# Moving a halo wait and one half of a PSUM copy in the projection stage of a convolution and FFN kernel

## The chip, the cores and the metric

The kernel runs on one core of a Trainium2 chip. The metric is the device time of one execution in microseconds. Three executions of the kernel before took 846.94, 847.69 and 848.04 us; the median is 847.69.

## The reference

The input x has 4 sequences of 2048 tokens with 256 channels. With xn the layer norm of x, the result is x plus an attention-like part plus a feed-forward part:

```python
proj = xn @ in_proj_w + in_proj_b
v = proj[..., :d]
for i in range(2):
    ctrl = proj[..., (i + 1) * d:(i + 2) * d]
    v = fft_conv(v, implicit_filter(i))                 # a long convolution
    xc = conv3(ctrl, conv_w[i]) + conv_b[i]             # 3 taps, depthwise
    v = v * (xc * sigmoid(xc @ gate_w[i] + gate_b[i]))  # gated control
attn = v @ out_proj_w + out_proj_b
ffn = bitlinear(relu(bitlinear(xn) + low_rank(xn)) ** 2)
out = x + attn + ffn
```

What matters here is the gated control: a convolution of three taps along the tokens, channel by channel, then a matrix product of its result, a sigmoid, and a product.

## The kernel before

The kernel has a setup stage, a projection stage (`project_stage`, line 520) and a mixing stage. The change lies in the projection stage alone. The tokens are cut into 16 chunks of 512, and the 2 x 256 control channels into four groups c = 0 to 3 of 128, one per 128 partitions. Groups 0 and 1 belong to order 0, groups 2 and 3 to order 1.

The stage is a software pipeline. Each engine runs through steps s = -1, 0, ..., 16 in an order written out by hand, and semaphores tie the engines together. In step s, `front` is the work on chunk s, `ahead` the preparation of chunk s+1 and s+2, and `back` the gated control of chunk s-1. All three are on from step 1 to step 14; step 15 has no chunk ahead, step 16 is back work alone. A batch has four chunks, so at s a multiple of 4 a sequence starts.

TensorE, in a step (lines 882 to 961): control projection of chunk s, one group c after the other, into the PSUM tile `pc` (6 matmuls a group, as every product is split into three of a high and a low part); the V projection into `pn`; `gates(0)`, the gate product of order 0 for chunk s-1, which waits for `xc_split` of groups 0 and 1; the transposes of chunk s+1; `gates(1)`, which waits for groups 2 and 3; then, after `gc_done` and `v_stored`, the transposes of the gated control into `pn`.

ScalarE (lines 792 to 873): `control(c)` copies a group of `pc` with its bias into the buffer `ctrl`; `first_tap(c)` computes tap 0 of the three into `xc`; `high(c)` writes the high part of `xc`; `sigmoid(c)`; the high part of the next chunk (line 862); `store_V(parity)`, two copies of V from `pn` into the tile `V` for even or odd blocks of 64 tokens (`to_V`, line 587; its instructions carry line 832); the copy of the gated control (line 872).

VectorE (lines 673 to 785): `halo(c)` copies the edge column between the chunks' buffers, which a tap at the chunk's edge reads; `tap(c, 1)` and `tap(c, 2)` add the other two taps (line 705); `low(c)` is the residual of `xc` behind its high part (line 711) and signals `xc_split`; `gated(c)` multiplies with the sigmoid (line 738); `next_low` is the residual of the next chunk (line 734); `statistics` is the layer norm's mean and variance, on which GpSimd's normalisation (line 508) waits.

A tap reads 512 of a buffer's 514 columns. Tap 0 needs only the column at the side that the chunk before filled, tap 2 the one at the other side. So before, `first_tap(c)` waits for the halo of the step before and `tap(c, 2)` for the halo of this step. SP's queue issues the loads of x, the stores of the split chunk and the store of the gated control of order 1 (line 649), for which `first_tap(2)` of the next step waits by `gc2_saved`.

Of the kernel before, what the change touches and what calls it, by code (L numbers as in the profile page):

```python
# [519 lines left out]
def project_stage(nc, x, xnT_hbm, gc2_hbm, ident, bv_row, V, GC1, Wv, Win, Wgate, eps, xt, x_loaded, xn_ready, norm, taps, bias_in, gc2_saved, xn, xcs, load_ahead, stored, weights_stored, store_weights, Wvs, peaks, flag, first_done, tail):  # L520
    with ExitStack() as ctx:
# [146 lines left out]
        def _(dve):  # L668
# [4 lines left out]
            def step(s, s0):  # L673
# [26 lines left out]
                def tap(c, k_, before, done):  # L700
                    if back:
                        if k_ == 2:
                            dve.wait_ge(halo_done, 4 * s + c + 1)
                        dve.wait_ge(before, 4 * s - 4 + c + 1)
                        dve.scalar_tensor_tensor(out=mixed(c), in0=tapped(ctrl[1 - par], c, k_), scalar=kw[:, c, k_:k_ + 1],  # L705
                                                 in1=mixed(c), op0=ALU.mult, op1=ALU.add).then_inc(done, 1)
# [48 lines left out]
                if s0 >= 0:  # L755

                    tap(0, 1, tap0_done, tap1_done)
                    halo(0)
                    tap(1, 1, tap0_done, tap1_done)
                    tap(0, 2, tap1_done, xc_ready)  # L760
                    halo(1)
                    tap(1, 2, tap1_done, xc_ready)
                    halo(2)
                    low(0)
                    halo(3)
                    low(1)
                    tap(2, 1, tap0_done, tap1_done)
# [5 lines left out]
                if s0 == 0:  # L773
                    next_low()
                    statistics(dve, 2, 2)
                if back:
                    gated(0)
                    gated(1)
# [10 lines left out]
        def _(act):  # L789
            act.wait_ge(bias_in, 16 * 11)  # L790

            def step(s, s0):
# [9 lines left out]
                def first_tap(c):  # L802

                    if back:
                        act.wait_ge(halo_done, 4 * s - 4 + c + 1)
# [22 lines left out]
                def store_V(parity):  # L828
                    act.wait_ge(v_mm, s + 1)
                    if s0 == 0:  # L830
                        act.wait_ge(stored, 16 * STORES)
                    to_V(lambda out, rows: act.activation(out, rows, ACT.Copy), act, s, s0, parity)

# [3 lines left out]
                control(0)  # L837
                first_tap(1)
                control(1)
                control(2)  # L840
                if back:
                    act.wait_ge(gate_mm, 4 * s)
# [3 lines left out]
                control(3)  # L846
                high(1)
                if back:
                    act.wait_ge(gc2_saved, 16 * s)
                first_tap(2)  # L850
                first_tap(3)
                if front and back:
                    store_V(1)
                high(2)
                high(3)
                if back:
                    sigmoid(0)
                    sigmoid(1)
# [4 lines left out]
                if s0 == 0:  # L863
                    store_V(1)
                if front:
                    store_V(0)
# [818 lines left out]
```

## Time and profile before

| | |
|---|---|
| median of three executions | 847.69 us |
| the profiled execution, its own time | 846.94 us |
| its span, first to last instruction | 845.3 us |
| TensorE busy | 815.8 us, 97% |
| weight loads busy (beside the matmuls) | 687.2 us, 81% |
| VectorE busy | 604.0 us, 71% |
| ScalarE busy | 516.3 us, 61% |
| GpSimd (POOL) busy | 194.9 us, 23% |
| mean granted clock of TensorE | 0.995 |

In the profile PE is TensorE, PEld its weight loads, DVE VectorE, ACT ScalarE, POOL GpSimd, and SPq the queue of SyncE. A granted clock of 1.00 is 2.4 GHz, 0.50 is 1.2 GHz. "idle before <- X" in square brackets is how long the engine waited before the instruction and for whom. A matmul's end is modelled, so matmuls in a row overlap in the list. The projection stage lies between about 47 and 310 us.

### The profile page before, as it was taken

How to read it: one execution, taken by the hardware profiler on the slowest of the kernel's cores; microseconds unless marked ns; L12 is line 12 of the kernel's file. 1: busy time of each engine (PE TensorE's matmuls, PEld its weight loads, DVE VectorE, ACT ScalarE, POOL GpSimd, SP SyncE). 2: the span in 40 equal slices, each digit the busy share in tenths (PEclk: the TensorE clock that was granted, in tenths of full speed). 3: DMA queues.
4: the chain of work that ended last, by engine and by line, in shares of the span. 5: the costliest groups of instructions: out<-in, count | busy, mean ns of one | idle time of the engine just before them, and what ended most of it. 6: DMA issues, size and time to landing. Idle time of an engine off the chain costs nothing.

```text
span 845.3 us, 24922 instructions
## 1 busy us (share of the span) xinstructions
PE 815.8 (97%) x9280; PEld 687.2 (81%) x9281; DVE 604.0 (71%) x992; ACT 516.3 (61%) x848; POOL 194.9 (23%) x235
## 2 busy tenths in 40 slices
PE   8799999999999978999999999999999999999997
PEld 3488888888888757888888888888888888888997
DVE  7979999999989755565565556566655666567887
ACT  6979989989989855455555555444444445443221
POOL 4945565565565000100000011000000000000000
PEclk9999999999999999999999999999999999999999
DMA  8863523432531568677868788658978887952895
GB/s 227 242 229 108 188 104 102 180 115 99 174 125 74 161 204 183 156 182 156 204 149 180 155 199 202 150 130 192 204 151 180 183 181 132 213 106 50 238 322 191
DMA packets 90541, 141.99 MB, mean 168 GB/s; under 512 B 12845, under 2 KB 70590, under 8 KB 89470
## 3 DMA queue, kind: packets, MB, share of 16 engines
q1 hardware_dynamic: 72846, 101.80, 50.0%
q0 software_dynamic: 7728, 28.05, 10.3%
q10 hardware_dynamic: 9920, 11.54, 4.2%
q8 instruction: 26, 0.43, 0.2%
q14 instruction: 21, 0.17, 0.1%
HBM read 97.39 MB, written 43.97 MB: 167 GB/s over the span
## 4 chain that ended last, share of the span: by engine, by line
PE 54%; DVE 5%; issue 4%; DVEq 0%
PE pp L1436 15%; PE py L1455 14%; PE pf L1405 13%; PE pf L1411 3%; PE py L1492 2%; PE py L1423 2%; DVE pp L1196 1%; DVE GC L1206 1%; PE pp L467 1%; PE pp L469 1%; PE pp L468 1%; DVE xb L1206 1%; PE pf L467 1%; PE pf L469 1%; PE pf L468 1%
## 5 line engine op out<-in xcount | busy, mean ns | idle before, releaser
L1340 ACT ACTIVATE r_hi<-r 128x512 fp32r<-128x512 f32 x128 | 80.8, 631 | 125.7 <-DVE r L1211 125.7
L1455 PEld LDWEIGHTS py<-vwin,lead 64*64 64x64 f32 x5120 | 133.0, 133 | 24.4 <-issue 24.4
L1335 ACT ACTIVATE r<-pf,fscale 128x512 f32<-128x512 f32 x128 | 88.0, 688 | 102.4 <-PE pf L1411 101.4
L1455 PE MATMUL py<-vwin,lead 64*64 64x128 f32 (+4 forms) x5120 | 147.0, 265 | 0.7 <-issue 0.7
L1405 PE MATMUL pf<-tokens,split_a 128*128 (+1 forms) x512 | 139.5, 394 | 0.3 <-issue 0.3
L1436 PE MATMUL pp<-wproj,r_hi 128*128 128x256 f32 x512 | 134.7, 296 | 4.6 <-DVE GC L1206 1.8
L1216 DVE TENSOR_TENSOR r_lo<-r,r_hi 128x512 fp32r<-128x512 f32 x128 | 88.1, 689 | 67.2 <-ACT r_hi L1340 67.1
L1436 PE MATMUL pp<-wproj,r_lo 128*128 128x256 f32 x512 | 126.9, 281 | 1.6 <-issue 1.6
L1436 PEld LDWEIGHTS pp<-wproj,r_hi 128*128 128x128 f32 x512 | 96.2, 188 | 21.8 <-issue 9.9
L508 POOL TENSOR_SCALAR lead<-lead,norms 128x256 f32<-128x256 f32 x64 | 111.0, 1744 | 3.8 <-POOL norms L502 3.4
L705 DVE SCALAR_TENSOR_TENSOR xc<-ctrls,taps,xc 128x512 f32<-128x512 f32 x128 | 96.4, 791 | 17.0 <-ACT xc L806 16.1
L1436 PEld LDWEIGHTS pp<-wproj,r_lo 128*128 128x128 f32 x512 | 96.3, 188 | 2.1
L1405 PEld LDWEIGHTS pf<-tokens,split_a 128*128 128x128 f32 x512 | 87.3, 188 | 12.4 <-issue 0.7
L1211 DVE TENSOR_TENSOR r<-r 128x512 f32<-128x512 f32 x128 | 87.7, 685 | 0.3
L1598 POOL DMA_DIRECT2D tokens<-xnT_hbm x30 | 15.9, 531 | 290.4 <-PE pf L1411 282.4
L1265 DVE TENSOR_TENSOR V<-py,GC 128x512 f32 (+1 forms) x32 | 22.1, 691 | 61.4 <-PE pp L1436 57.5
L1267 DVE COPY V<-py 128x512 f32 (+1 forms) x32 | 22.1, 692 | 55.2 <-PE pp L1436 55.2
L467 PE MATMUL pc<-tokens,wgate_hi 128*128 128x512 f32 x128 | 52.5, 410 | 5.0 <-DVE tokens L711 3.8
L806 ACT ACTIVATE xc<-ctrls,taps 128x512 f32<-128x512 f32 x64 | 49.9, 806 | 1.1 <-DMA gc_hbm<-xc 1.1
L469 PE MATMUL pc<-tokens,wgate_hi 128*128 128x512 f32 x128 | 50.6, 395 | 0.0
L468 PE MATMUL pc<-tokens,wgate_lo 128*128 128x512 f32 x128 | 50.5, 395 | 0.0
L1411 PE MATMUL pf<-split_b 128*128 128x512 f32 x128 | 50.3, 393 | 0.0
(206 smaller groups left out, 1603.9 us busy)
## 6 DMA issues: line engine op xcount, KB each, us to landing
lead<-filters SPq DMA_DIRECT2D x128, 320.0 KB, 6.2
xnT_hbm<-split_b SPq DMA_DIRECT2D x30, 512.0 KB, 3.7
tokens<-xnT_hbm POOLq DMA_DIRECT2D x30, 512.0 KB, 4.8
lead<-in_attn_x SPq DMA_DIRECT2D x16, 512.0 KB, 3.9
gc_hbm<-xc SPq DMA_DIRECT2D x16, 512.0 KB, 2.6
GC<-gc_hbm SPq DMA_DIRECT2D x32, 256.0 KB, 6.2
out<-GC ACTq DMA_DIRECT2D x15, 512.0 KB, 6.8
GC<-in_attn_x POOLq DMA_DIRECT2D x9, 512.0 KB, 7.1
```

Source lines behind the costliest of these rows:

```text
L467: pe.matmul(out, w[0], x[0], start=start, stop=False, **more)
L469: return pe.matmul(out, w[0], x[1], start=False, stop=stop, **more)
L508: last = pool.tensor_scalar(buf[:, i, :], buf[:, i, :], mv[:, i, 0:1], rs[:, i:i + 1], ALU.subtract, ALU.mult)
L705: dve.scalar_tensor_tensor(out=mixed(c), in0=tapped(ctrl[1 - par], c, k_), scalar=kw[:, c, k_:k_ + 1], in1=mixed(c), op0=ALU.mult, op1=ALU ...
L1211: dve.tensor_tensor(r[j][:, :], r[j][:, :], r[j][:, :], ALU.mult).then_inc(sq_done, 1)
L1216: dve.tensor_tensor(r_lo[j][:, :], r[j][:, :], r_hi[j][:, :].bitcast(F32), ALU.subtract).then_inc(r_split, 1)
L1335: act.activation(r[j][:, :], pf[:, j, :], ACT.Relu, scale=fscale[:, m:m + 1]).then_inc(relu_done, 1)
L1340: act.activation(r_hi[j][:, :], r[j][:, :], ACT.Copy).then_inc(r_hi_done, 1)
L1405: last = pe.matmul(pf[:, m % 2, :], tern[:, k, ws], tokens(even, part, k), start=(k == part == 0), stop=False)
L1411: pe.matmul(pf[:, m % 2, :], ranks[:, ws], zs, start=False, stop=True).then_inc(fc_mm, 1)
L1436: last = pe.matmul(pp[:, i, :], part[m % 2][:, i * P:(i + 1) * P], wproj[:, m, :], start=(m == 0 and n == 0 and i % 2 == 0), stop=(m == HT ...
L1455: last = pe.matmul(py[g % 2][q * BW:(q + 1) * BW, side, l, :, A:NB], tile[rows, q * PAIR + l, j * BW:(j + 1) * BW], vwin[g % 2][rows, q, l ...
```

## The change

Three things are edited, all in the projection stage, in the programs of VectorE and ScalarE.

The wait for the halo of this step (`halo_done`, 4 * s + c + 1) is taken out of `tap(c, 2)` on VectorE and put into `first_tap(c)` on ScalarE, in the place of the wait for the halo of the step before.

The order of both programs is changed to go with it: VectorE issues `halo(c)` ahead of the taps of group c, and `tap(2, 1)` between `low(0)` and `low(1)`. ScalarE issues `control(0)` ahead of `first_tap(0)`, `control(3)` ahead of `high(0)`, and `first_tap(2)`, with its wait for `gc2_saved`, ahead of `high(1)`.

The V copies of parity 0 go from ScalarE to VectorE, behind `low(3)` (in step 0 behind the statistics) and ahead of `gated(0)`. Those of parity 1 stay on ScalarE and stand behind `high(3)`, not ahead of `high(2)`.

```diff
--- before.py
+++ after.py
@@ -699,8 +699,6 @@
 
                 def tap(c, k_, before, done):
                     if back:
-                        if k_ == 2:
-                            dve.wait_ge(halo_done, 4 * s + c + 1)
                         dve.wait_ge(before, 4 * s - 4 + c + 1)
                         dve.scalar_tensor_tensor(out=mixed(c), in0=tapped(ctrl[1 - par], c, k_), scalar=kw[:, c, k_:k_ + 1],
                                                  in1=mixed(c), op0=ALU.mult, op1=ALU.add).then_inc(done, 1)
@@ -754,17 +752,17 @@
 
                 if s0 >= 0:
 
+                    halo(0)
                     tap(0, 1, tap0_done, tap1_done)
-                    halo(0)
+                    halo(1)
+                    tap(0, 2, tap1_done, xc_ready)
                     tap(1, 1, tap0_done, tap1_done)
-                    tap(0, 2, tap1_done, xc_ready)
-                    halo(1)
+                    halo(2)
                     tap(1, 2, tap1_done, xc_ready)
-                    halo(2)
+                    halo(3)
                     low(0)
-                    halo(3)
+                    tap(2, 1, tap0_done, tap1_done)
                     low(1)
-                    tap(2, 1, tap0_done, tap1_done)
                     tap(3, 1, tap0_done, tap1_done)
                     tap(2, 2, tap1_done, xc_ready)
                     tap(3, 2, tap1_done, xc_ready)
@@ -773,6 +771,11 @@
                 if s0 == 0:
                     next_low()
                     statistics(dve, 2, 2)
+                if front:
+                    dve.wait_ge(v_mm, s + 1)
+                    if s0 == 0:
+                        dve.wait_ge(stored, 16 * STORES)
+                    to_V(dve.tensor_copy, dve, s, s0, 0)
                 if back:
                     gated(0)
                     gated(1)
@@ -802,7 +805,7 @@
                 def first_tap(c):
 
                     if back:
-                        act.wait_ge(halo_done, 4 * s - 4 + c + 1)
+                        act.wait_ge(halo_done, 4 * s + c + 1)
                         act.activation(mixed(c), tapped(ctrl[1 - par], c, 0), ACT.Identity, bias=kb[:, c:c + 1],
                                        scale=kw[:, c, 0:1]).then_inc(tap0_done, 1)
 
@@ -825,34 +828,34 @@
 
                 if front and s0 >= 1:
                     act.wait_ge(xc_ready, 4 * s)
-                def store_V(parity):
-                    act.wait_ge(v_mm, s + 1)
-                    if s0 == 0:
-                        act.wait_ge(stored, 16 * STORES)
-                    to_V(lambda out, rows: act.activation(out, rows, ACT.Copy), act, s, s0, parity)
-
+                control(0)
                 if back:
                     act.wait_ge(gcT_mm, s)
                 first_tap(0)
-                control(0)
+                control(1)
                 first_tap(1)
-                control(1)
                 control(2)
+                control(3)
                 if back:
                     act.wait_ge(gate_mm, 4 * s)
                 if s0 == 1:
                     act.wait_ge(weights_stored, 16 * WEIGHT_STORES)
                 high(0)
-                control(3)
-                high(1)
                 if back:
                     act.wait_ge(gc2_saved, 16 * s)
                 first_tap(2)
+                high(1)
                 first_tap(3)
-                if front and back:
-                    store_V(1)
                 high(2)
                 high(3)
+                def store_V():
+                    act.wait_ge(v_mm, s + 1)
+                    if s0 == 0:
+                        act.wait_ge(stored, 16 * STORES)
+                    to_V(lambda out, rows: act.activation(out, rows, ACT.Copy), act, s, s0, 1)
+
+                if front and back:
+                    store_V()
                 if back:
                     sigmoid(0)
                     sigmoid(1)
@@ -861,9 +864,7 @@
                     act.wait_ge(xn_saved[0], 16 * s + 16)
                     act.activation(xn[0][:, :, :], pT[:, :, :], ACT.Copy).then_inc(xn_hi_done, 1)
                 if s0 == 0:
-                    store_V(1)
-                if front:
-                    store_V(0)
+                    store_V()
                 if back:
                     sigmoid(2)
                     sigmoid(3)
```

## Rows read from the trace of the kernel before

**Rows 1.** Windows: busy us of each engine, granted clock, DMA share, GB/s

```profile
126.00:142.00 16.00, 15.90 (x90) 13.52 (x89) 14.66 (x30) 14.42 (x23) 9.44 (x11) 1.00 0.37 131
300.00:310.00 10.00, 6.78 (x33) 5.06 (x31) 6.72 (x10) 6.07 (x9) 0.00 (x0) 1.00 0.38 126
```

**Rows 2.** TensorE's waits, 45 to 320: us in total, times, longest

```profile
PE pc L467 <- DVE tokens L711: 3.8, 4, 2.3
...
PEld pT L893 <- POOL lead L508: 0.5, 1, 0.5
```

**Rows 3.** Timeline of TensorE, a steady step: start us, duration us, instruction

```profile
117.76 0.48 PE L467 MATMUL pc<-split_b,split_a 128*128 128x512 f32 x1
...
118.99 0.39 PE L469 MATMUL pc<-split_b,split_a 128*128 128x512 f32 x1
...
126.13 0.40 PE L467 MATMUL pc<-tokens,wgate_hi 128*128 128x512 f32 x1
...
128.92 1.03 PE L893 MATMUL pT<-ident,lead 128*128 128x128 f32 x8
130.06 0.49 PE L467 MATMUL pc<-tokens,wgate_hi 128*128 128x512 f32 x1
...
133.74 0.48 PE L467 MATMUL pc<-split_b,split_a 128*128 128x512 f32 x1
```

**Rows 4.** Timeline of ScalarE, the same step

```profile
119.04 0.81 ACT L806 ACTIVATE xc<-ctrls,taps 128x512 f32<-128x512 f32 x1
119.75 0.68 ACT L800 ACTIVATE ctrls<-pc,taps 128x512 f32<-128x512 f32 x1
```

**Rows 5.** Timeline of VectorE, the same step

```profile
119.88 0.76 DVE L705 SCALAR_TENSOR_TENSOR xc<-ctrls,taps,xc 128x512 f32<-128x512 f32 x1 [0.28 <-ACT xc L806]
...
124.74 0.69 DVE L711 TENSOR_TENSOR tokens<-xc,tokens 128x512 fp32r<-128x512 f32 x1
...
131.54 1.23 DVE L734 TENSOR_TENSOR split_b<-pT,split_b 128x1024 fp32r<-128x1024 f32 x1 [0.33 <-ACT split_b L862]
...
134.33 1.25 DVE L738 TENSOR_TENSOR xc<-pc,xc 128x512 f32<-128x512 f32 x2
```

**Rows 6.** Groups: busy us, mean ns; two single lines: min/median/max ns

```profile
L705 DVE SCALAR_TENSOR_TENSOR xc<-ctrls,taps,xc 128x512 f32<-128x512 f32 x105 | 79.8, 797 | 10.1 <-ACT xc L806 9.4
...
L806 ACT ACTIVATE xc<-ctrls,taps 128x512 f32<-128x512 f32 x53 | 41.4, 806 | 0.0
L800 ACT ACTIVATE ctrls<-pc,taps 128x512 f32<-128x512 f32 x52 | 35.6, 685 | 8.0 <-PE pc L469 7.4
...
L812 ACT ACTIVATE tokens<-xc 128x512 fp32r<-128x512 f32 x52 | 32.6, 627 | 3.2 <-DVE xc L705 2.6
...
L687 DVE COPY ctrls<-ctrls x48: 156/170/362, 56.7 to 284.2; 128x2 f32<-128x2 f32 x48
...
L1267 DVE COPY V<-py x32: 690/692/692, 549.4 to 769.6; 128x512 f32 x28, 128x512 f32<-128x512 f32 x4
```

**Rows 7.** POOL's timeline, and the landing of line 649's stores

```profile
137.60 7.08 POOL L508 TENSOR_SCALAR lead<-lead,norms 128x256 f32<-128x256 f32 x4 [0.21 <-POOL norms L502]
...
DMA to landing us min/median/max: 2.6/2.6/5.8
```

**Rows 8.** Timeline of ScalarE and VectorE around step 1

```profile
52.65 2.53 ACT L832 ACTIVATE V<-pn 64x512 f32<-64x512 f32 x4 [1.97 <-PE pn L469]
...
53.55 0.40 DVE L484 BATCH_NORM_AGGREGATE norms<-norms 128x2 f32<-128x6 f32 x4
```

**Rows 9.** Timelines of TensorE, ScalarE and SP's queue, steps 15, 16

```profile
289.68 0.49 PE L467 MATMUL pc<-tokens,wgate_hi 128*128 128x512 f32 x1 [0.59 <-DVE tokens L711]
...
300.11 1.52 ACT L806 ACTIVATE xc<-ctrls,taps 128x512 f32<-128x512 f32 x2 [1.11 <-DMA gc_hbm<-xc]
...
302.87 0.82 SPq L1598 DMA_DIRECT2D tokens<-xnT_hbm  x2
```

**Rows 10.** Windows, as rows 1, the start of the mixing stage

```profile
312.00:314.00 2.00, 2.00 (x19) 1.05 (x21) 0.52 (x3) 1.06 (x4) 0.43 (x1) 0.50 1.01 332
```

## Prediction

> **What bounds the kernel now.** I read the table by stage first. The kernel has a projection stage (about 47 to 310 us) and a mixing stage behind it. In the sixteen-microsecond windows of the projection stage the tensor engine is busy 15.90 of 16.00 us, VectorE 14.66 and ScalarE 14.42, all at clock 1.00 (eleven windows one after the other show the same 15.90) [rows 1]. So one step takes 16.0 us because TensorE has 16.0 us of work in it. The list of TensorE's waits confirms it: over the stage it waits for VectorE's residual (line 711) four times, 3.8 us in all [rows 2], none of them in a steady step. The edit touches only VectorE and ScalarE, so the question is by how much their chain may grow before TensorE waits for it.
>
> Take the steady step whose first control matmul starts at 117.76 us and count from there. Control group 0 ends at 118.99+0.39, that is 1.62. The gate matmuls of order 0 start at 8.37 (126.13) and are back to back with the V matmuls before them. The next transposes start at 11.16, the gate matmuls of order 1 at 12.30, and the next step at 15.98 [rows 3]. What gates(0) needs is low(1): it starts at 6.98 and ends at 7.67 (124.74+0.69) [rows 5]. The cover is 0.70 us. ScalarE gets there early because first_tap(0) starts at 1.28, before control group 0 has even ended, and waits for nobody [rows 4].
>
> **The change, part by part.**
>
> *The halo wait moves from the last tap to the first.* Before, first_tap(c) waited for a halo of the step before, long done. Now it waits for halo(c) of this step, which waits for control(c), which waits for matmuls. A chain that ran on two engines side by side becomes a zigzag. Prices: first tap 0.81, control 0.69, high 0.63, tap 0.80 as means [rows 6] (0.76 for the single tap of this step), low 0.69 [rows 5]. A hand-over between the two engines is 0.03 to 0.05: the first tap ends at 119.85, VectorE's tap starts at 119.88 [rows 4, 5]. Behind one another on one engine the starts are closer than the durations, by 0.1 on ScalarE and 0.07 on VectorE: 119.04 to 119.75 for an 0.81 tap. A halo copy reads 0.16 to 0.36 [rows 6], and by that I let it delay its successor by 0.1 to 0.4. In the new order, first ScalarE's zigzag: control(0) 1.66 to 2.35; halo(0) 2.38 to 2.55; first_tap(0) 2.60 to 3.41. It stood at 1.28 to 2.09, so the chain already lost 1.32 here. control(1), which now stands behind the blocked first_tap(0), 3.30 to 3.99; tap(0,1) 3.44 to 4.20; halo(1) 4.13 to 4.49; first_tap(1) 4.53 to 5.34. Meanwhile tap(0,2) 4.53 to 5.28. ScalarE runs on without a gap: control(2) 5.24, control(3) 5.82, high(0) 6.40 to 7.02, first_tap(2) 6.92 to 7.73, high(1) 7.62 to 8.24. VectorE: tap(1,1) 5.37 to 6.13, halo(2), tap(1,2) 6.30 to 7.05, halo(3), low(0) 7.30 to 7.98, tap(2,1) 7.90 to 8.66, low(1) 8.60 to 9.28.
>
> The added items before low(1) are the two waits and tap(2,1), which stood behind low(1) before. So low(1) ends at 9.28 instead of 7.67. With all halos cheap it is 9.1, with all at 0.4 it is 9.6.
>
> TensorE then starts gates(0) at 9.34, 0.97 late, and a matmul behind a break lasts 0.49 instead of 0.40 [rows 3], so 0.1 more. That makes 1.05 us a step; with the bounds of low(1), 0.85 to 1.4. Nothing later gives it back: gates(1) needs low(3), at 12.9, and TensorE gets there at 13.35; the next step's control matmuls need next_low, at about 16.7, and start at 17.03.
>
> *Half of the V copies move from ScalarE to VectorE.* ScalarE loses two copies of 0.63 (four took 2.53 [rows 8]), 1.15 us a step start to start. VectorE gains two, between low(3) and gated(0). The trace has no such copy there. The bounds are 0.63, what ScalarE takes, and 0.80, the dearest VectorE instruction of 512 elements; I take 0.69, a VectorE copy out of PSUM of 512 elements [rows 6], the nearest in engine and source, so 1.4 us (up to 1.6). VectorE's loop: low(1) ends 9.28, tap(3,1), tap(2,2), tap(3,2) to 11.5, low(2), low(3) to 12.9, V copies to 14.25, gated(0), gated(1) to 15.6. next_low needs ScalarE's hi part, at 15.4 by its own order (high(3), V, two sigmoids, hi copy), so VectorE is the later by 0.2. From next_low to the end of gated(3) it is 4.0 us as now (131.54 to 135.58 [rows 5]), so 19.6; halo(0) of the next step is wanted at 17.03+2.38 = 19.4. Both loops come out at 17.0 to 17.2 us. The cost of the V copies is therefore about nothing on top, but their cover is gone too: every 0.1 us more on VectorE would be on the path.
>
> POOL stays covered. Its rows are ready at 137.60+7.08 [rows 7], 10.94 of their step, and wanted at 11.16; the statistics end 0.5 us later in the new step, so 11.5, and they are wanted at 12.2. On the SP queue the loads and stores keep their order and move with their producers; gc2_saved in a steady step is set 2.6 us after its issue [rows 7], at about 5, wanted at 6.9.
>
> *The ends of the stage.* In step 1 ScalarE was held by four V copies, 52.65 to 55.18 [rows 8]. Now the two on VectorE run from 53.98 (behind the statistics) to 55.35 [rows 8] and hold halo(0) instead. From halo(0) to low(1) is 6.9 by the table, so low(1) ends at 62.25. Before, it ended some 6.4 behind the start of first_tap(0) (1.28 to 7.67 above), at 61.5. That is +0.7; of the 0.5 us for which the weight loads waited for POOL there [rows 2] most goes into it, net +0.4. Steps 2 to 14: 13 x 1.05 = 13.7. Step 15 has no transposes between the gates, and TensorE waited 0.59 for low(3) there already [rows 9]: low(3) is late by the full 0.9. In step 16 first_tap(2) waits for the store of gc2 until 300.11 [rows 9]. This wait now stands ahead of high(1), so low(1) lies behind it, and high(1) pushes first_tap(3) back by one slot: +0.7. That store is the one that took 5.8 us to land [rows 7]; if a store issued 0.9 later lands sooner, up to 0.9 comes back, which I leave to the range. gates(0) then ends 2.6 us later and so does the issue of the last token loads on SP, 305.5 instead of 302.87 [rows 9]. The mixing stage's first matmuls come behind 311, so some 6 us are left, just over the slowest landing shown, 5.8 [rows 7]: covered, by little.
>
> Sum: 0.4 + 13.7 + 0.9 + 0.7 = 15.7 us. The profiled execution has a span of 845.3 and a time of 846.94, so 862.6; the median of the runs, 847.69, lies 0.75 higher, so 863.4 us.
>
> **The rivals.**
>
> *Faster, because ScalarE is relieved (845.7 us).* ScalarE gets its chain 1.15 us shorter, and in step 1 it is free at 53.9 instead of 55.2. If that, and not the halo, set low(1), TensorE's waits ahead of step 16 would vanish: of the 3.8 us all but the longest, 1.5, and the 0.5 of the weight loads [rows 2], so -2.0. It decides if low(1) ends before 8.3 in a steady step. Against it: TensorE already has no gap to give in a steady step [rows 1], and the first tap cannot start before 2.6. The Trainium skill, "TensorEngine Tiling (Array Packing)", section PSUM Bottleneck, says to use both ScalarE and VectorE for emptying PSUM, which is what this edit does and which speaks for this case. The trace does not bear it out here: both engines are equally busy already, to 0.24 us, and neither ends the step [rows 1].
>
> *No change (847.7 us).* The cover of 0.70 would have to hold the growth. The first tap's 1.32 alone is twice that.
>
> *VectorE becomes the bound outright (869 us).* 14.66 us busy [rows 1] plus 1.4 is 16.1, plus the 0.9 for which it now waits for first_tap(0) and tenths between the taps, some 17.5 a step: 13 x 1.5 + 2 = 21.5 us. For it: the two loops are level in my table, and every small excess falls on VectorE. Against: 17.5 needs every halo copy at 0.4.
>
> *TensorE's clock falls in the new gaps (885 us).* Right behind the stage, after TensorE had waited twice, the granted clock of two microseconds reads 0.50, the level of 1.2 GHz [rows 10]; with some of the next to it about 3 us of work at half speed, a loss of 1.5 us. In each of 14 steps that would be 21 more. Against: from 300 to 310, with 3.2 us of waiting, the clock stays 1.00 [rows 1], and these gaps are 1 us in 17. The Trainium skill, "TensorE: Matmul & The Clock Gate", section "What's actually happening", has the clock depend on how busy the array has recently been; by that rule short gaps between long stretches of work would leave it at 2.4 GHz.
>
> **How the numbers follow.** The forecast 863.4 gets 0.70, VectorE as bound 0.14, the clock 0.03, a partial loss of about 5 us (steady chain some 0.7 shorter than in my table, 853) 0.04, no change 0.05, faster 0.04. A change of under 0.2% (1.7 us) cannot be told from none. So slower 0.91, same 0.05, faster 0.04. The low bound of a step, 0.85, gives 860.5 and the high one, 1.4, gives 868.5; 856 to 871 takes in part of the neighbours and leaves out the clock and the unchanged cases.
>
> **What would show it.** In the trace after: a step of about 17.1 us; a TensorE wait of about 1 us for line 711's residual at the start of gates(0) in each steady step, clock 1.00; first_tap(0) starting behind a halo copy, some 1.3 us later after the step's start; VectorE copies of V at 0.6 to 0.7, and VectorE near 16 us busy a step. Wrong if line 711 is not what TensorE waits for, or if the step stays 16.0.

## The result and the profile after

The changed kernel takes 862.9 us (median of four, 862.57 to 863.42) against 847.87 us for the kernel before beside it. The ratio is 1.0178 with a 95% interval of 1.0154 to 1.0203: 15 us slower. The forecast was 863.4, in the range 856 to 871. Its total holds, and that it is near to half a microsecond is partly luck: the steady steps cost 1.8 us more than forecast and the ends of the stage 1.1 less. The runs below also show that its account of the cause is only partly right: the order of instructions that came with the halo wait delays TensorE by more than the wait does.

The measure of a step in all that follows is the distance between two starts of ScalarE's copy of the gated control, which ends each step. In the kernel before (line 872), and then in the changed kernel (line 873), timeline of ScalarE, the ends of steps 1, 14, 15 and 16:

```profile
70.15 1.02 ACT L872 ACTIVATE GC<-pn 128x1024 f32 x1 [0.30 <-PE pn L960]
...
278.01 1.03 ACT L872 ACTIVATE GC<-pn 128x1024 f32<-128x1024 f32 x1 [0.21 <-PE pn L960]
...
293.65 1.02 ACT L872 ACTIVATE GC<-pn 128x1024 f32<-128x1024 f32 x1 [0.21 <-PE pn L960]
...
309.16 1.02 ACT L872 ACTIVATE GC<-pn 128x1024 f32<-128x1024 f32 x1 [0.21 <-PE pn L960]
```

```profile
70.25 1.02 ACT L873 ACTIVATE GC<-pn 128x1024 f32 x1 [0.30 <-PE pn L961]
...
293.60 1.03 ACT L873 ACTIVATE GC<-pn 128x1024 f32<-128x1024 f32 x1 [0.21 <-PE pn L961]
...
309.84 1.02 ACT L873 ACTIVATE GC<-pn 128x1024 f32<-128x1024 f32 x1 [0.21 <-PE pn L961]
...
325.51 1.02 ACT L873 ACTIVATE GC<-pn 128x1024 f32<-128x1024 f32 x1 [0.21 <-PE pn L961]
```

Steps 2 to 14 took (278.01-70.15)/13 = 15.99 us before and (293.60-70.25)/13 = 17.18 us after. So 15.5 of the 16.5 us by which the span grew (845.3 to 861.8) lie in these thirteen steps. Step 1 ends 0.10 later, step 15 costs 0.60 and step 16 0.16 more. From the last of these copies to the end of the span it is 536.1 us before and 536.3 after: the mixing stage takes as long as before.

One steady step of the changed kernel, as windows like [rows 1]:

```profile
121.83:138.99 17.16, 16.37 (x88) 13.51 (x89) 15.59 (x32) 13.50 (x20) 10.05 (x10) 1.00 0.32 119
```

TensorE was busy 15.90 of 16.00 us and is now busy 16.37 of 17.16 (a matmul's end is modelled, so a part of a gap counts as busy), VectorE went from 14.66 to 15.59 and ScalarE from 14.42 to 13.50. The granted clock reads 1.00 in this step, with its gap of 0.78 us, and in every other steady step. Who makes TensorE wait, against [rows 2]:

```profile
PE pc L467 <- DVE tokens L709: 15.1, 18, 2.0
...
PEld pT L894 <- POOL lead L508: 6.1, 13, 0.5
```

Both grew: the wait for VectorE's residual from 3.8 to 15.1 us (four to eighteen times), and the weight loads' wait for POOL's rows from 0.5 us once to 6.1 us in thirteen steps. The second line was not forecast. The step that starts at 121.83, TensorE, against [rows 3]:

```profile
121.83 0.49 PE L467 MATMUL pc<-split_b,split_a 128*128 128x512 f32 x1
...
131.18 0.49 PE L467 MATMUL pc<-tokens,wgate_hi 128*128 128x512 f32 x1 [0.78 <-DVE tokens L709]
...
134.25 1.09 PE L894 MATMUL pT<-ident,lead 128*128 128x128 f32 x8
135.09 0.48 PE L467 MATMUL pc<-tokens,wgate_hi 128*128 128x512 f32 x1
...
137.97 1.04 PE L961 MATMUL pn<-ident,xc 128*128 128x128 f32 x8
138.99 0.49 PE L467 MATMUL pc<-split_b,split_a 128*128 128x512 f32 x1
```

gates(0) starts 131.18-121.83 = 9.35 after the step's start (8.37 before), and the transposes 3.07 behind it (2.79 before). That is 0.98 + 0.28, with 0.08 back in the rest of the step, and 1.18 in all. Of the 0.28, 0.1 is the longer first matmul behind the break, which the prediction had priced, and 0.18 the wait for POOL's rows. ScalarE and VectorE in the same step, against [rows 4, 5]:

```profile
123.52 0.69 ACT L803 ACTIVATE ctrls<-pc,taps 128x512 f32<-128x512 f32 x1 [0.54 <-PE pc L469]
124.67 0.82 ACT L809 ACTIVATE xc<-ctrls,taps 128x512 f32<-128x512 f32 x1 [0.46 <-DVE ctrls L687]
...
128.26 0.62 ACT L815 ACTIVATE tokens<-xc 128x512 fp32r<-128x512 f32 x1
128.78 0.81 ACT L809 ACTIVATE xc<-ctrls,taps 128x512 f32<-128x512 f32 x1
129.49 0.62 ACT L815 ACTIVATE tokens<-xc 128x512 fp32r<-128x512 f32 x1
...
133.95 1.34 ACT L855 ACTIVATE V<-pn 64x512 f32 x2
...
136.47 1.03 ACT L865 ACTIVATE split_b<-pT 128x1024 fp32r<-128x1024 f32 x1
```

```profile
123.23 1.26 DVE L736 TENSOR_TENSOR xc<-pc,xc 128x512 f32<-128x512 f32 x2
124.41 0.16 DVE L687 COPY ctrls<-ctrls 128x2 f32<-128x2 f32 x1
125.52 0.75 DVE L703 SCALAR_TENSOR_TENSOR xc<-ctrls,taps,xc 128x512 f32<-128x512 f32 x1 [0.95 <-ACT xc L809]
...
129.70 0.74 DVE L703 SCALAR_TENSOR_TENSOR xc<-ctrls,taps,xc 128x512 f32<-128x512 f32 x1
130.37 0.68 DVE L709 TENSOR_TENSOR tokens<-xc,tokens 128x512 fp32r<-128x512 f32 x1
...
134.59 1.39 DVE L592 COPY V<-pn 64x512 f32 x2
...
137.63 1.23 DVE L732 TENSOR_TENSOR split_b<-pT,split_b 128x1024 fp32r<-128x1024 f32 x1 [0.34 <-ACT split_b L865]
```

first_tap(0) (124.67) starts 2.84 after the step's start, behind the halo copy of 124.41, and VectorE is idle for 0.95 us until it ends. The halo copy itself does not wait for control(0), which ended at 124.21: it follows gated(3), which ended at 124.49. (Instructions in a row overlap a little in the list.) high(0), first_tap(2) and high(1) follow one another without a gap from 128.26, then come tap(2,1) at 129.70 and low(1) at 130.37 on VectorE, and TensorE starts 0.13 behind its end. The next step's first control matmul (138.99) starts 0.13 behind the end of next_low (137.63+1.23); before, this lead was 0.97 (131.54+1.23 against 133.74 [rows 3, 5]).

### The profile page after: what moved, and what is told of

The parts are those of the page before. It is cut to its first block, busy times and chain, and to the rows that moved or that the text cites. A ratio compares the mean times of both kernels' runs of the same rounds, so it can differ in the third digit from the quotient of the medians.

```text
span 861.8 us, 24840 instructions
## 1 busy us (share of the span) xinstructions
PE 819.5 (95%) x9280; PEld 686.0 (80%) x9281; DVE 621.9 (72%) x1024; ACT 501.8 (58%) x816; POOL 202.4 (23%) x235
## 4 chain that ended last, share of the span: by engine, by line
PE 52%; DVE 5%; issue 4%; DVEq 0%; ACT 0%; ACTq 0%
PE pp L1437 15%; PE py L1456 14%; PE pf L1406 12%; PE pf L1412 3%; PE py L1493 2%; PE py L1424 2%; DVE pp L1197 2%; DVE GC L1207 1%; DVE xb L1207 1%; PE pp L467 1%; PE pp L469 1%; PE pp L468 1%; PE pf L469 1%; PE pf L467 1%; PE pf L468 1%
## 5 line engine op out<-in xcount | busy, mean ns | idle before, releaser
L508 POOL TENSOR_SCALAR lead<-lead,norms 128x256 f32<-128x256 f32 x64 | 118.8, 1865 | 3.8 <-POOL norms L502 3.4
L467 PE MATMUL pc<-tokens,wgate_hi 128*128 128x512 f32 x128 | 53.6, 419 | 15.1 <-DVE tokens L709 15.1
L809 ACT ACTIVATE xc<-ctrls,taps 128x512 f32<-128x512 f32 x64 | 51.9, 810 | 15.3 <-DVE ctrls L687 10.3
L815 ACT ACTIVATE tokens<-xc 128x512 fp32r<-128x512 f32 x64 | 40.2, 628 | 29.3 <-DVE xc L703 28.7
```

Of the source, the lines that this page charges most:

```text
L467: pe.matmul(out, w[0], x[0], start=start, stop=False, **more)
L508: last = pool.tensor_scalar(buf[:, i, :], buf[:, i, :], mv[:, i, 0:1], rs[:, i:i + 1], ALU.subtract, ALU.mult)
```

## The experiments

A column of its own for the mean of the thirteen steady steps is of more use here than the total, since step 16 differs by some microseconds from kernel to kernel. It is taken from one profiled execution of each kernel, and the intervals of the totals do not separate kernels whose steps differ by 0.1 us. The kernels ran in three groups, each beside its own runs of the kernel before (medians 848.79, 849.48 and 848.77). The parts of the edit are:

- H: first_tap waits for this step's halo, with what this forces (control(c) ahead of first_tap(c), halo(c) ahead of tap(c,1));
- O: the other new orders (control(3) ahead of high(0), first_tap(2) ahead of high(1), tap(2,1) ahead of low(1)); the runs with the old halo waits have the orders of H as well;
- V0: the parity-0 copies on VectorE;
- V1: ScalarE's own copies behind high(3), not ahead of high(2).

| run | what it is | steady step, us | ratio to before (95%) |
|---|---|---|---|
| before | | 15.99 | 1 |
| e9 | H | 16.47 | 1.0094 (1.0057 to 1.0130) |
| e2 | V0 | 16.51 | 1.0098 (1.0065 to 1.0132) |
| e12 | control(3) ahead of high(0) alone | 16.55 | 1.0105 (1.0057 to 1.0152) |
| e10 | O and the orders of H, old waits | 16.70 | 1.0125 (1.0086 to 1.0163) |
| e8 | H, O; parity 0 left out | 16.71 | 1.0087 (1.0055 to 1.0119) |
| e6 | H, O, V0 | 16.82 | 1.0114 (1.0073 to 1.0155) |
| e11 | H, V0 | 16.82 | 1.0132 (1.0095 to 1.0169) |
| e7 | O, V0, old waits | 16.91 | 1.0130 (1.0091 to 1.0170) |
| e3 | O, V0, V1, old waits | 17.08 | 1.0164 (1.0134 to 1.0193) |
| e1 | H, O, V1; parity 0 left out | 17.09 | 1.0176 (1.0149 to 1.0203) |
| e4 | H, V0, V1, of O only control(3) | 17.11 | 1.0170 (1.0143 to 1.0196) |
| after | H, O, V0, V1 | 17.18 | 1.0178 (1.0154 to 1.0203) |
| e5 | H, O, V1; parity 0 on ScalarE | 17.53 | 1.0261 (1.0231 to 1.0291) |

**e1, the parity-0 copies left out.**

```diff
-                if front:
-                    dve.wait_ge(v_mm, s + 1)
...
-                    to_V(dve.tensor_copy, dve, s, s0, 0)
```

Half of V keeps stale values in this kernel, so its output is not the reference's; TensorE's waits for the copies (`v_stored`) are lowered to match.

> The changed kernel with the two V copies of parity 0 left out altogether (half of V keeps stale values, so the output is not the reference's); halo waits and orders as changed. In the changed kernel a steady step takes 17.17 us, and its first halo copy starts at 2.6 to 2.7 after the step's first matmul, where control(0) is done at 2.36: VectorE's gated(3) ends too late by 0.3. Theory A (two near-level loops: the halo zigzag through TensorE is worth 16.9 a step, VectorE's own loop with the V copies 17.17): the step falls to 16.9 and the time to 859 to 860. Rival B (the V copies are the cost, the halo wait is covered): the step falls to 16.0 to 16.2, time 848 to 850. Rival C (the halo wait alone sets everything): 17.17 and 863 stay.

The step is 17.09 and the time 863.3: the copies cost 0.09 of the step at most. Theory A's 16.9 was too low and rival B is out by far. The numbers are nearest to rival C's, but its reason, the halo wait alone, does not hold (e3 and e6 below). Why the copies cost so little is in its own timeline, VectorE and then ScalarE:

```profile
133.42 1.29 DVE L736 TENSOR_TENSOR xc<-pc,xc 128x512 f32<-128x512 f32 x2 [1.26 <-ACT pc L814]
135.04 1.22 DVE L732 TENSOR_TENSOR split_b<-pT,split_b 128x1024 fp32r<-128x1024 f32 x1 [0.33 <-ACT split_b L860]
...
133.88 1.03 ACT L860 ACTIVATE split_b<-pT 128x1024 fp32r<-128x1024 f32 x1
```

Without its copies VectorE is idle for 1.26 us ahead of gated(0), and next_low (135.04) still waits for the high part on ScalarE (133.88 to 134.91), which stands behind high(3), two V copies and two sigmoids. In the changed kernel VectorE makes its copies while ScalarE makes its own, so leaving them out only leaves VectorE idle.

**e2, the parity-0 copies moved, nothing else.**

```diff
+                if front:
+                    dve.wait_ge(v_mm, s + 1)
...
+                    to_V(dve.tensor_copy, dve, s, s0, 0)
                 if back:
                     gated(0)
...
-                if front:
-                    store_V(0)
```

> The kernel before with one edit: the V copies of parity 0 moved from ScalarE to VectorE, between low(3) and gated(0). Waits and order of halos, taps and highs as before. VectorE was busy 14.66 of 16.0 us and gets 1.39 more (its two copies as the changed kernel shows them), so 16.05. Theory A: VectorE is now level with TensorE's 16.0, its small idle times are eaten, a step takes 16.0 to 16.4, the time is 848 to 853. Rival B (V copies are the cost): a step of 17 and 860 or more.

Steps of 16.02 and 17.1 us in turn, 16.51 in the mean, and 857.8 us: more than theory A gave, less than rival B. 6.8 us lie in the steady steps and 2.7 in step 16, where the last gc2 store took 7.0 us to land in this profile. TensorE shows the pattern; the transposes of three steps in a row:

```profile
131.72 1.09 PE L896 MATMUL pT<-ident,lead 128*128 128x128 f32 x8 [1.20 <-POOL lead L508]
...
147.42 1.04 PE L896 MATMUL pT<-ident,lead 128*128 128x128 f32 x8
...
164.84 1.09 PE L896 MATMUL pT<-ident,lead 128*128 128x128 f32 x8 [1.20 <-POOL lead L508]
```

In every second step TensorE waits 1.20 us for POOL's normalised rows, since the statistics stand behind the V copies on VectorE. The steps between have no such wait. Why it comes in every second step only was not tried.

**e4, high(1) and low(1) ahead again.**

```diff
                     low(0)
+                    low(1)
                     tap(2, 1, tap0_done, tap1_done)
-                    low(1)
...
                 high(0)
+                high(1)
...
                 first_tap(2)
-                high(1)
```

> The changed kernel with high(1) ahead of first_tap(2) on ScalarE and low(1) ahead of tap(2,1) on VectorE, as before the change. low(1) then ends some 0.65 us earlier in the step. Theory A' (VectorE's own loop sets the step of 17.17, TensorE only waits in it): gates(0) starts earlier, TensorE waits as long somewhere else, the step stays 17.1 to 17.2; step 16 gains up to 0.7 us; time 861.5 to 863. Rival (the sum of the prediction taken literally: the step is TensorE's work plus its wait for low(1)): the step falls by 0.65 to 16.5 and the time to 854 to 855.

17.11 us and 863.2 us, as theory A' said; the sum of the prediction taken literally would have given 16.5. TensorE's own timeline shows where the gain went:

```profile
147.69 0.49 PE L467 MATMUL pc<-tokens,wgate_hi 128*128 128x512 f32 x1 [0.23 <-DVE tokens L709]
...
151.35 1.09 PE L894 MATMUL pT<-ident,lead 128*128 128x128 f32 x8 [0.60 <-POOL lead L508]
```

The wait at gates(0) shrank from 0.78 (0.91 a step later) to 0.23 us, and TensorE now waits 0.60 us for POOL at the transposes. So low(1) is not what sets the period of the changed kernel. The loop that goes from one step's next_low over statistics, gated(2), gated(3), halo(0), the taps, high(3), ScalarE's V copies, two sigmoids and the high part to the next next_low has only hand-overs between its members in the changed kernel's trace, and the next step's control matmuls start right behind next_low. So this loop over VectorE and ScalarE sets the period, and TensorE's waits at two places only fill up what it leaves. e6 below shortens the loop, and the step with it.

**e5, the parity-0 copies back on ScalarE.**

```diff
                 if s0 == 0:
                     store_V()
+                if front:
+                    store_V(0)
```

> The changed kernel with the V copies of parity 0 back on ScalarE, behind the high part of the next chunk as before the change; halo waits and orders as changed. Theory A: the halo wait is the whole loss, and ScalarE, with 1.15 us more ahead of its last two sigmoids and the copy of line 873, comes late to control(0) by about 0.5 us, so a step takes 17.2 to 17.5 and the time is 863 to 867: the move of the V copies pays a little where the halo wait is there. Rival B (V copies are the cost): near 848 to 850.

17.53 us a step and 871.4 us; theory A's ranges ended at 17.5 and 867. TensorE, one wait more than in the changed kernel:

```profile
150.34 0.49 PE L467 MATMUL pc<-tokens,wgate_hi 128*128 128x512 f32 x1 [0.84 <-DVE tokens L709]
...
157.65 1.09 PE L958 MATMUL pn<-ident,xc 128*128 128x128 f32 x8 [0.59 <-ACT V L850]
```

The transposes of the gated control (157.65) wait for the V copy on ScalarE. In the kernel before they had a lead of 0.41 us (131.29+1.25 against 132.95), ScalarE and TensorE:

```profile
131.29 1.25 ACT L832 ACTIVATE V<-pn 64x512 f32 x2
...
132.95 1.04 PE L960 MATMUL pn<-ident,xc 128*128 128x128 f32 x8
```

With H, O and V1 in place, the move of the parity-0 copies to VectorE pays 0.35 us a step; from the kernel before (e2) it costs 0.52. The same edit has both signs.

**e3, the old halo waits, all else as changed.**

```diff
-                        act.wait_ge(halo_done, 4 * s + c + 1)
+                        act.wait_ge(halo_done, 4 * s - 4 + c + 1)
```

> The changed kernel with the halo waits as they were: first_tap(c) waits for the halo of the step before, tap(c,2) for this step's. Orders and V copies stay as changed. In the changed kernel VectorE is idle 0.95 us ahead of its first tap, for first_tap(0). Theory: that idle time goes, but control(3) still waits for TensorE at 5.74 and first_tap(3) stands four instructions behind it, so tap(3,1) comes only 0.3 us earlier and the step goes from 17.17 to 16.8 or 16.9; time 857 to 860. Rival (the wait itself is the whole loss, the new orders and V copies cost nothing): a step of 16.0 and 848.

17.08. Taking the new wait out of the changed kernel gives back 0.10 us a step, and the intervals of the two totals overlap. Theory (16.8 to 16.9) and rival (16.0) both expected more.

**e6, e8 and e7: ScalarE's own copies back ahead of high(2)**, with all else as changed (e6), without parity 0 (e8), and with the old halo waits (e7).

```diff
+                if front and back:
+                    store_V()
                 high(2)
                 high(3)
-                if front and back:
-                    store_V()
```

> The changed kernel with ScalarE's own V copies (parity 1) back ahead of high(2), where ScalarE is idle for 1.8 us a step waiting for tap(2,2); everything else as changed. The run without the parity-0 copies took 17.09 us a step because next_low waits for the high part on ScalarE, behind high(3), V copies and two sigmoids. Theory (the loop VectorE - ScalarE - VectorE sets the step): ScalarE's part shortens by 1.3 but VectorE's own V copies then bind, 0.35 to 0.4 us earlier: a step of 16.8, time 857 to 859. Rival (the loop through TensorE and low(1) sets it): 17.1 and 862.

> As the run with ScalarE's V copies ahead of high(2), and VectorE's V copies of parity 0 left out altogether (half of V keeps stale values). What is left of the change is the halo wait with its orders. Theory: both V terms are off the loop, next_low comes 1.2 us earlier, the statistics too, so POOL's rows are in time again; the loop of control(0), halo(0), first_tap(0), low(1), gates(0) through TensorE sets the step at 16.5 to 16.7, time 853 to 856. Rival B (no loop but that of the V copies costs anything): 16.0 and 848. Rival C (the halo wait alone is worth the full loss): 17.1 and 862.

> The changed kernel with the halo waits as they were and ScalarE's V copies back ahead of high(2). Left of the change: parity 0 of V on VectorE and the new orders. Theory: as in the run with the V move alone (16.02 and 17.1 in turn, mean 16.5), VectorE's copies make the statistics late, POOL's rows come late and TensorE waits for them: 16.4 to 16.7 a step, time 853 to 858. Rival (VectorE's copies are covered once no halo wait is in the way): 16.0 to 16.1 and 848 to 850.

e6 gives 16.82, as the theory said, and 859.5 us, just above its range: 0.36 us of the step come from the place of ScalarE's copies. In the changed kernel ScalarE is idle for 1.81 us ahead of high(2), and its V copies stand behind that gap and not in it. e8 gives 16.71 (expected 16.5 to 16.7), so VectorE's copies add 0.11. e7 gives 16.91, slower than forecast (16.4 to 16.7); steps of 16.77 and 17.07 take turns, as in e2, and the longer ones have the late rows of POOL. It is no faster than e6, which has the new halo wait in addition. So in a step that has the new orders the new wait costs 0.10 us in one pair (after against e3) and -0.09 in the other (e6 against e7).

**e10, the orders alone**, old halo waits, V copies where they were. ScalarE's part against the kernel before, which has the orders of H too (control(c) ahead of first_tap(c)):

```diff
                 control(2)
+                control(3)
...
                 high(0)
-                control(3)
-                high(1)
...
                 first_tap(2)
+                high(1)
```

> The kernel before with the changed kernel's orders of halo, tap, low, control and high, and nothing else: first_tap(c) waits for the old halo, both parities of V stay on ScalarE where they were. With the old waits and all else as changed, control(3) at 5.74 (TensorE) was followed by high(0), first_tap(2), high(1), and low(1) behind tap(2,1) ended at 9.26. Theory A'': the same chain is there without the V copies, low(1) ends at 9.2 to 9.3 and a step takes 16.9 to 17.0, time 860 to 862: the orders alone are worth the loss. Rival (halo wait and V copies are the loss): 16.0 to 16.2, 848 to 851.

16.70 and 859.1 us, a little less than expected. The step is as long as in e8 (16.71), which has the new waits but no parity-0 copies at all. In both gates(0) starts about 9.4 after the step's start, behind a wait of 0.84. The chain, ScalarE, VectorE and TensorE:

```profile
143.93 0.69 ACT L800 ACTIVATE ctrls<-pc,taps 128x512 f32<-128x512 f32 x1 [0.67 <-PE pc L469]
144.52 0.61 ACT L812 ACTIVATE tokens<-xc 128x512 fp32r<-128x512 f32 x1
145.04 0.80 ACT L806 ACTIVATE xc<-ctrls,taps 128x512 f32<-128x512 f32 x1
145.75 0.61 ACT L812 ACTIVATE tokens<-xc 128x512 fp32r<-128x512 f32 x1
...
146.75 0.68 DVE L711 TENSOR_TENSOR tokens<-xc,tokens 128x512 fp32r<-128x512 f32 x1
...
147.56 0.49 PE L467 MATMUL pc<-tokens,wgate_hi 128*128 128x512 f32 x1 [0.84 <-DVE tokens L711]
```

high(0) (144.52) stands behind control(3) (143.93), which waited 0.67 us for TensorE's last control group; first_tap(2) and high(1) follow, then tap(2,1) and low(1), and TensorE has waited 0.84 us. The step started at 138.16, so low(1) ends at 9.27 of it. This is the chain of the changed kernel's step, to a tenth, without a new wait in it.

**e9, the halo wait with only the orders that it forces.**

```diff
+                    halo(0)
                     tap(0, 1, tap0_done, tap1_done)
-                    halo(0)
...
-                        act.wait_ge(halo_done, 4 * s - 4 + c + 1)
+                        act.wait_ge(halo_done, 4 * s + c + 1)
```

> The kernel before with the new halo waits and only the orders that they force: control(c) ahead of first_tap(c), halo(c) ahead of tap(c,1). high(0) stays ahead of control(3), high(1) ahead of first_tap(2), low(1) ahead of tap(2,1), and both parities of V stay on ScalarE where they were. Worked out from the durations: first_tap(0) 2.6 after the step's start as in the changed kernel, high(0) 5.9, high(1) 7.0, low(1) 7.7 to 8.4, against 8.37 for TensorE. Theory A'' (the orders that came with the halo wait are what makes TensorE wait, the wait itself is inside the cover of 0.70 to 0.15): a step of 16.0 to 16.2, time 848 to 852. Rival, as predicted (first_tap(0) 1.3 us later means low(1) 1.3 us or more later): a step of 16.7 to 17.1, time 857 to 862.

16.47 and 856.2 us, between theory and rival in both. TensorE shows what both left out:

```profile
136.22 0.48 PE L467 MATMUL pc<-split_b,split_a 128*128 128x512 f32 x1
...
144.77 0.50 PE L467 MATMUL pc<-tokens,wgate_hi 128*128 128x512 f32 x1
...
148.96 0.50 PE L467 MATMUL pc<-tokens,wgate_hi 128*128 128x512 f32 x1 [0.25 <-DVE tokens L709]
```

gates(0) starts 8.55 after the step's start, 0.18 late: low(1) ends at 8.42 (7.67 before), at the late end of what was worked out. But gates(1) then waits a second time, 0.25 us for low(3), and starts at 12.74, not at 12.30. In the kernel before low(3) ended so, VectorE's timeline of the step of [rows 5]:

```profile
128.46 1.47 DVE L711 TENSOR_TENSOR tokens<-xc,tokens 128x512 fp32r<-128x512 f32 x2
```

128.46+1.47 is 12.17 after the start, and gates(1) starts at 12.30 [rows 3]. The cover there was 0.13 us, against 0.70 at gates(0). I had read only the larger one.

**e11, H and V0.** The diff is e9's with e2's.

> As the run with the new halo waits in the orders that they force, with the V copies of parity 0 on VectorE: the halo wait and the V move of the change, without its other orders. Theory A'' with VectorE full: 16.05 us of VectorE work plus 0.9 idle ahead of the first tap; low(3) 1 us later than before, V copies, next_low, statistics behind: a step of 16.7 to 17.0, time 857 to 861, POOL's rows late in every step. Rival (the orders are all that costs): 16.0 to 16.5, 848 to 855.

16.82, as the theory said. The waits of TensorE in steady steps:

```profile
PE pT L894 <- POOL lead L508: 9.8, 12, 0.9
```

It is POOL now, for which TensorE waits in twelve of the thirteen steps: the halo wait makes low(3) late, the copies stand behind it, and the statistics behind them.

**e12, one swap.**

```diff
                 control(2)
+                control(3)
...
                 high(0)
-                control(3)
```

> The kernel before with one swap on ScalarE: control(3) ahead of high(0). It tests the cover that I read, 0.70 us between the end of low(1) and gates(0). control(3) waits for TensorE until 5.74, high(0) then starts at 6.33 instead of 4.97, low(1) ends at 8.28 instead of 7.67, 0.1 ahead of gates(0) at 8.37. Theory (the cover is 0.70): a step of 16.0 to 16.05, time 847.5 to 849. Rival (the cover is smaller, or the swap alone is what costs): 16.4 or more, 853 or more.

16.55, the rival's side. gates(0) starts 8.74 after the step's start and gates(1) at 12.93:

```profile
135.85 0.49 PE L467 MATMUL pc<-split_b,split_a 128*128 128x512 f32 x1
...
144.59 0.50 PE L467 MATMUL pc<-tokens,wgate_hi 128*128 128x512 f32 x1 [0.16 <-DVE tokens L711]
...
148.78 0.49 PE L467 MATMUL pc<-tokens,wgate_hi 128*128 128x512 f32 x1 [0.25 <-DVE tokens L711]
```

The swap moves high(0) as worked out, and VectorE is then idle for 1.04 us ahead of low(0). But low(1) ends at 8.61, not at 8.28, so TensorE waits at gates(0) already. The later taps and low(3) slip too, by more than the 0.13 us of cover at gates(1), so TensorE waits there a second time. One swap of two instructions on an engine with idle time in every step costs 0.56 us a step.

## Why the prediction was right, and where it was not

*The bound.* That TensorE sets the step before, and that the question is how far VectorE and ScalarE may slip, held. The covers did not: the prediction read 0.70 us at gates(0) and took it for the only one. There are five waits of TensorE with a small cover: gates(0) on low(1), 0.70; gates(1) on low(3), 0.13; the transposes on POOL's rows, 0.2 (10.94 against 11.16 in the prediction's own numbers); the transposes of the gated control on the V copies, 0.41; the next step's control matmuls on next_low, 0.97. e9 and e12 run into the second as well as the first, e2 and e11 into the third, e5 into the fourth, and the changed kernel has the fifth used up.

*The schedule up to low(1).* gates(0) was worked out at 9.34 and starts at 9.35 (9.3 to 9.5 from step to step). That the two agree to a hundredth is luck, as the route was off in places that cancel: first_tap(0) at 2.84, not 2.60, as VectorE's gated(3) comes late to the halo copy, and cheaper halo copies after it.

*The step, 1.05 us.* It measured 1.19, 15.5 us for thirteen steps instead of 13.7. On TensorE the missing part shows up at the term "POOL stays covered". POOL in the step from 121.83, and then one of its small operations in the kernel before:

```profile
125.78 0.56 POOL L502 TENSOR_TENSOR norms<-norms 128x4 f32<-128x4 f32 x1
126.55 7.64 POOL L508 TENSOR_SCALAR lead<-lead,norms 128x256 f32<-128x256 f32 x4 [0.21 <-POOL norms L502]
```

```profile
120.19 0.52 POOL L498 TENSOR_TENSOR norms<-norms 128x4 f32<-128x4 f32 x1
```

Its rows are ready at 134.19, 12.36 after the start, not 11.5. The statistics end 0.82 later than before in their step (123.32, against 118.43 in the step from 117.76), not 0.5, and from their end to the last row it takes 10.87 us instead of 10.24. Nearly all of this second part lies in the four rows of line 508, 7.64 us instead of 7.05 (7.08 in [rows 7]). The small operations ahead of them take as long as before, but another one is slow: line 502 took 0.56 us here and mostly 0.20 before, line 498 took 0.21 here and 0.52 before. It is each time the one that meets one of VectorE's first taps (125.52 to 126.27 here, 119.88 to 120.64 before), and it ends 0.06 to 0.08 behind the tap, in every step of both traces. The Trainium skill, "SBUF — State Buffer", section "Who interferes with whom", says that a VectorE instruction with two SBUF inputs contends with a GpSimd instruction that reads SBUF, and that issue order decides who blocks. The trace agrees in these rows; no run here tried it apart. VectorE's taps do not stand still beside the long rows of line 508: they take 0.74 to 0.78 us there. Why those rows went from 1757 to 1903 ns in the mean stays open.

The wait for POOL does not set the period of the changed kernel either. This is read from the trace, not tried: the transposes end at 135.34 (134.25+1.09), and the high part on ScalarE, which needs them, starts 1.13 later, behind the V copies and two sigmoids. TensorE takes 1.02 us from the transposes of the gated control to the next step's first matmul (137.97 to 138.99), against 0.79 before (132.95 to 133.74), so it stands idle there once more. The prediction's own table had the nearer number: its loop over VectorE ended at 19.6 where halo(0) was wanted at 19.4, which is a step of 17.2 and not of 17.03. The sum took TensorE's 17.03 and put the loop down as "about nothing on top".

*The halo wait as the cause.* This is the step that failed in its reason. The prediction put the delay of low(1), from 7.67 to 9.28, down to "the two waits and tap(2,1)", with first_tap(0)'s 1.32 us as its root. The runs say that the new orders give the whole delay by themselves: low(1) ends at 9.22 in the changed kernel, at 9.27 in e10, which has no new wait, and at 8.42 in e9, which has the wait and not the new orders. Over half of it is one swap, control(3) ahead of high(0): it ties VectorE's residuals to TensorE's last control group and alone puts the end of low(1) at 8.61 (e12). The prediction's schedule has this order, control(3) at 5.82 and high(0) at 6.40, but no charge for it.

The step's length says the same. H alone costs 0.48 (e9), O with the old waits 0.71 (e10). With V0 in place all four combinations ran: 16.51 with neither (e2), 16.82 with H (e11), 16.91 with O (e7), 16.82 with both (e6). Two delays on parallel paths into the same instruction do not add up. H and O with both parities of V where they were before did not run; e8, with 0.72, leaves the parity-0 copies out.

*The V copies.* Two of 0.69, as taken (1.39 for both). "About nothing on top" holds in the changed kernel, where leaving them out gives back 0.09 (e1), and 0.11 in e8 against e6. But the move from ScalarE to VectorE costs 0.52 by itself (e2), 0.35 beside H (e11 against e9), 0.21 beside O (e7 against e10), and gains 0.35 beside H, O and V1 (e5). What the prediction did not price is the new place of ScalarE's own copies: 0.36 us of the step (e6 against after), nearly a third of the loss. It stood in the prediction's order of ScalarE ("high(3), V, two sigmoids, hi copy"), as a part of the loop, without a charge.

*The ends.* Step 1: +0.4 forecast, +0.10 measured. Step 15: +0.9, measured +0.60. Step 16: +0.7, measured +0.16; its last store took 5.4 us to land instead of 5.8, the case that was left to the range. Together 1.1 us less than forecast, against 1.8 more in the steady steps. The four terms add up to 16.35 us of span where 15.7 was forecast, and the medians moved by 15.0.

*The rivals.* The granted clock stayed at 1.00 in the steady steps. "VectorE becomes the bound outright", at 17.5 a step, did not come with the price given, but its direction was right: the loop that sets 17.18 runs over VectorE and ScalarE (e4), and VectorE is busy 15.59 of 17.16 (near 16 was forecast) and idle for 0.95 of the rest, waiting for first_tap(0). The case for a faster kernel rested on sharing PSUM copies between ScalarE and VectorE. The Trainium skill, "TensorEngine Tiling (Array Packing)", section PSUM Bottleneck, recommends using both, for the case that PSUM copies become the bottleneck once tiling has made TensorE faster. Here they are not the bottleneck: moving two copies alone (e2) costs 0.98% (0.65 to 1.32), and e5 against the changed kernel shows the move gaining 0.35 us a step where ScalarE is late.

None of the variants beats the kernel before.

## What to carry to other kernels

Where one engine is full and others feed it, list every wait of the full engine with its own slack before costing an edit, and cost the edit against the smallest slack behind it; here five waits had 0.13 to 0.97 us. Work out each loop from one step to the next as well, and forecast from the longest one. Changes on feeding engines that reach such a step in parallel do not add, so a part that gives back little when it is taken out of the whole may cost nearly half of the loss alone. In this kernel an instruction that waits for the full engine (control(3)) was better behind the one that does not (high(0)), and ScalarE's copies were better in the gap where it is idle anyway.

## What was not expected of the hardware

POOL operations of four elements a partition (lines 496 to 502) took 0.20 us, and 0.36 to 0.76 where they met a VectorE tap of two SBUF operands, behind whose end they ended by 0.06 to 0.08. TensorE's granted clock stayed at 1.00 with a wait of 0.8 to 0.9 us in every step of 17. The last gc2 store took between 5.4 and 7.0 us to land, from kernel to kernel, and 2.6 us in a steady step.
